# A three-direction selective scan: the third direction in its own order, its last scan in two halves, and small operations moved to GpSimd

### What does this kernel compute?

```python
def selective_scan(u, delta, A, B, C):
    def step(h, inp):
        u_, de_, b_, c_ = inp
        dA = jnp.exp(de_[..., None] * A)
        h = h * dA + (de_ * u_)[..., None] * b_[:, None, :]
        y = jnp.einsum('bdn,bn->bd', h, c_)
        return (h, y)
...
    y = selective_scan(x, delta, A, Bm, Cm)
    y = y + Dp[None, :, None] * x
    return y * silu(z)
...
xz_s = xz.reshape(b, 2 * D_INNER, NSLICES, m).swapaxes(-1, -2).reshape(b, 2 * D_INNER, l)
y_s = mamba_dir(xz_s, ...)
y_s = y_s.reshape(b, D_INNER, m, NSLICES).swapaxes(-1, -2).reshape(b, D_INNER, l)
y = y_f + y_b + y_s
```

### What was edited?

In the third direction the scan's inputs are put into slice order once, by four ScalarE copies during the second direction, into the buffers of the first; inject, Exp and GpSimd's product then run on plain views. The sum of the first two directions is closed after the second one and copied to SBUF by ScalarE; the third has its own sum. TensorE turns the first sum back with 16 fp32 matmuls ahead of the last collect, and adds the third one's transposes through a strided output. The skip term becomes one sum over the directions, made on GpSimd, and 8 matmuls in place of 24. The last scan is cut in two, so that GpSimd multiplies its first half while VectorE scans the second; VectorE multiplies one half, not three. The delta additions and low parts of directions two and three go from VectorE to GpSimd. The gated product and the output projection are ordered by halves of slices.

```diff
-        fold = cv(DI)
-        d_diag = cv(DIRS, DI)
+        skip_sum = cv(HALF)
+        skip_part = cv(HALF)
...
+        def in_order(dr):
+
+            return full[:, ORDER[0] if dr == 2 else dr]
+
+        TURNS = [(q, h) for q in range(2) for h in range(2)]
+        TURN_AFTER = (1, 3, 4, 6)
+        y01 = full[:, 1, DELTA]
+        STEP_HALF = STEP // 2
+
         def product_half(n, h):
 
-            dr = ORDER[-1]
-            to = from_pixels(dr, hc_ring[:, n % RING])
-            a, b = (sliced(dr, ring[:, n % RING]) for ring in (hs_ring, c_ring))
-            return tuple(v[:, :, SLICES // 2 * h:SLICES // 2 * (h + 1)] for v in (to, a, b))
+            return tuple(ring[:, n % RING, half(h)] for ring in (hc_ring, hs_ring, c_ring))
+
+        def by_step_half(a, b):
+
+            return a.rearrange("p (s b m) -> p b s m", s=SLICES, b=2)[:, b]
...
-            def collect(slot, first=False):
-                collect_half(slot, 0, first)
-                collect_half(slot, 1, first).then_inc(S("y_acc"), 1)
-
-            def skip(k, n):
-
-                dr, h, c = ORDER[k], n // 4, n % 4
+            def collect(slot, first=False, last=False):
+                collect_half(slot, 0, first, last)
+                collect_half(slot, 1, first, last).then_inc(S("y_acc"), 1)
+
+            def back_of_two():
+
+                pe.wait_ge(S("scan"), DIRS * NI - 1)
+                for b in range(2):
+                    some = ident.rearrange("p (s b m) -> p b s m", s=2, b=2)[:, b]
+                    for c in range(2 * QUADS):
+                        mm(ps[:, b, STEP * c:STEP * c + STEP], y01[:, P * c:P * c + P], some, start=(c == 0), stop=False, skip_group_check=True)
+
+            def back_of_last(b):
+                pe.wait_ge(S(f"y_turned{b}"), 1)
+                for c in range(QUADS):
+                    m = P // SLICES * c
+                    last = mm(ps[:, b, :].rearrange("p (s m) -> p m s", s=SLICES)[:, m:m + P // SLICES], y_t[:, HALF * b + P * c:HALF * b + P * c + P],
+                              ident, start=False, stop=(c == QUADS - 1), is_transpose=True, skip_group_check=True)
+                last.then_inc(S("y_back"), 1)
+
+            def skip(n):
+
+                h, c = n // 4, n % 4
                 rows = slice(DI * h, DI * h + DI)
-                mm(ps[:, 6 + h, P * c:P * c + DI], u[rows, dr, P * c:P * c + P], d_diag[rows, dr], start=False, stop=False, skip_group_check=True)
+                mm(ps[:, 6 + h, P * c:P * c + DI], skip_sum[rows, P * c:P * c + P], ident[rows, rows], start=False, stop=False, skip_group_check=True)
...
-                    if k or n:
-                        skip(k, n)
-                    if k * NI + n < DIRS * NI - 2:
+                    if k == 1 and 2 <= n < 2 + QUADS:
+                        if n == 2:
+                            pe.wait_ge(S("skip_sum"), 1)
+                        skip(2 * (n - 2))
+                        skip(2 * (n - 2) + 1)
+                    if (k, n) == (DIRS - 1, 0):
+                        pe.wait_ge(S("y01"), 2)
+                    if (k, n) == (DIRS - 1, NI - 2):
+                        back_of_two()
+                    if k * NI + n < DIRS * NI - 1:
                         pe.wait_ge(S("hc"), k * NI + n + 1)
-                        collect(hc_ring[:, n % RING], first=(k == n == 0))
-                    if k == n == 0:
-                        skip(0, 0)
-
-            before, final = (hc_ring[:, n % RING] for n in (NI - 2, NI - 1))
-            pe.wait_ge(S("hc"), DIRS * NI - 1)
-            collect_half(before, 0)
+                        collect(hc_ring[:, n % RING], first=(k in (0, DIRS - 1) and n == 0), last=((k, n) == (1, NI - 1)))
+
+            final = hc_ring[:, (NI - 1) % RING]
+            pe.wait_ge(S("hc"), DIRS * NI)
+            collect_half(final, 0, last=True).then_inc(S("y_half0"), 1)
             pe.wait_ge(S("hc_last"), 1)
-            collect_half(final, 0, last=True).then_inc(S("y_half0"), 1)
-            pe.wait_ge(S("hc_last"), 2)
-            collect_half(final, 1)
-            pe.wait_ge(S("hc_last"), 3)
-            collect_half(before, 1, last=True).then_inc(S("y_half1"), 1)
-            pe.wait_ge(S("c_copied"), DIRS * NI)
+            collect_half(final, 1, last=True).then_inc(S("y_half1"), 1)
...
             open_sum(0)
-            for h in range(2):
-                pe.wait_ge(S(f"y_turned{h}"), 1)
-                for c in range(4 * h, 4 * h + 4):
-                    last = pe.transpose(ps[:, 4 + h, P * (c % 4):P * (c % 4) + P], y_t[:, P * c:P * c + P], ident)
-                last.then_inc(S("y_back"), 1)
+            back_of_last(0)
             open_sum(1)
-            for h in range(2):
-                pe.wait_ge(S("gated"), h + 1)
-                mm(ps[:, 2 + h, :], w_out[:], gated[:, half(h)], start=False).then_inc(S("mamba"), 1)
+            back_of_last(1)
+            for b in range(2):
+                pe.wait_ge(S("gated"), b + 1)
+                for h in range(2):
+                    last = mm(ps[:, 2 + h, :].rearrange("p (s b m) -> p b s m", b=2, m=STEP_HALF)[:, b], w_out[:],
+                              gated[:, HALF * b + TQ * h:HALF * b + TQ * h + TQ], start=False, stop=(b == 1), skip_group_check=True)
+                    if b == 1:
+                        last.then_inc(S("mamba"), 1)
...
-            def steps_done(dr, n):
-                ve.wait_ge(S("ln"), n + 1)
-                ve.wait_ge(S("relu_less"), n + 1)
-                tt(steps[:, dr, DELTA], steps[:, dr, DELTA], ln_e[:, dr], ALU.add).then_inc(S("delta"), 1)
-
             dr = ORDER[0]
-            steps_done(dr, 0)
-            ve.wait_ge(S("delta"), 1)
+            ve.wait_ge(S("ln"), 1)
+            ve.wait_ge(S("relu_less"), 1)
+            own(tt(steps[:, dr, DELTA], steps[:, dr, DELTA], ln_e[:, dr], ALU.add))
+            own.sync()
...
-            def low(dr, n):
-                ve.wait_ge(S("mid"), n)
-                tt(split[0:C, dr], rest[0:C, dr], split[0:C, dr], ALU.subtract).then_inc(S("lo"), 1)
-
             def inject(k, n):
                 dr = ORDER[k]
                 b_rep = bank2(2 * (n % 2))
                 ve.wait_ge(S("b_rep"), k * NI + n + 1)
                 ve.wait_ge(S("full_own"), 2)
-                ve.wait_ge(S(f"full{dr}"), FULL_LOADS[dr])
-                tt(sliced(dr, b_rep), from_pixels(dr, full[:, dr, DU]), sliced(dr, b_rep), ALU.mult).then_inc(S("dbu"), 1)
+                if dr == 2:
+                    ve.wait_ge(S("turned_full"), len(TURNS))
+                else:
+                    ve.wait_ge(S(f"full{dr}"), FULL_LOADS[dr])
+                tt(b_rep, in_order(dr)[:, DU], b_rep, ALU.mult).then_inc(S("dbu"), 1)
 
             def scan(k, n):
                 ve.wait_ge(S("da"), k * NI + (n + 1))
                 past(ve, "hc", k * NI + (n - RING + 1))
                 ve.wait_ge(S("dbu"), k * NI + n + 1)
                 states, decay, add = (turned_round(ORDER[k], v) for v in (hs_ring[:, n % RING], da[:, n % 2], bank2(2 * (n % 2))))
-                ve.tensor_tensor_scan(states, decay, add, 0.0, ALU.mult, ALU.add).then_inc(S("scan"), 1)
+                if (k, n) == (DIRS - 1, NI - 1):
+                    ve.tensor_tensor_scan(states[:, half(0)], decay[:, half(0)], add[:, half(0)], 0.0, ALU.mult, ALU.add).then_inc(S("scan_half"), 1)
+                    ve.wait_ge(S("scan_half"), 1)
+                    ve.tensor_tensor_scan(states[:, half(1)], decay[:, half(1)], add[:, half(1)], states[:, HALF - 1:HALF],
+                                          ALU.mult, ALU.add).then_inc(S("scan"), 1)
+                else:
+                    ve.tensor_tensor_scan(states, decay, add, 0.0, ALU.mult, ALU.add).then_inc(S("scan"), 1)
 
             for k in range(DIRS):
                 for n in range(NI):
                     inject(k, n)
-                    if k == n == 0:
-                        steps_done(ORDER[1], 1)
                     scan(k, n)
-                    if k == 0 and n == DELTA_AFTER:
-                        steps_done(ORDER[2], 2)
-                    if k == 0 and n in LOW_AFTER:
-                        low(ORDER[LOW_AFTER.index(n) + 1], LOW_AFTER.index(n) + 2)
 
             ve.wait_ge(S("scan"), DIRS * NI)
             ve.wait_ge(S("c_copied"), DIRS * NI)
             past(ve, "y_acc", DIRS * NI - RING)
-            for n, h in ((NI - 1, 0), (NI - 1, 1), (NI - 2, 1)):
-                tt(*product_half(n, h), ALU.mult).then_inc(S("hc_last"), 1)
+            tt(*product_half(NI - 1, 1), ALU.mult).then_inc(S("hc_last"), 1)
             ve.wait_ge(S("y_half1"), 1)
             ve.tensor_copy(y_t[:, half(1)], ps[:, 7, :]).then_inc(S("y_turned1"), 1)
             ve.wait_ge(S("zs"), 1)
-            for h in range(2):
-                ve.wait_ge(S("y_back"), h + 1)
-                tt(gated[:, half(h)], ps[:, 4 + h, :], zs[:, half(h)], ALU.mult).then_inc(S("gated"), 1)
+            for b in range(2):
```

(80 more changed lines are left out.)

### What does the profiler show before the change?

One profiled execution on the slowest core, in us unless ns is written; L12 is line 12 of the kernel. 1 busy time (PEld: TensorE's weight loads), 2 busy tenths in 40 slices (PEclk: granted clock), 3 DMA queues, 4 the chain that ended last, 5 costly groups with the idle time before them and its releaser, 6 DMA issues.

```text
span 255.6 us, 3230 instructions; the slowest of 8 cores (251.8 to 255.6 us)
## 1 busy us (share of the span) xinstructions
PE 216.3 (85%) x1117; PEld 137.9 (54%) x1117; DVE 205.4 (80%) x286; ACT 144.0 (56%) x232; POOL 116.8 (46%) x86
## 2 busy tenths in 40 slices
PE   5899984588899999894878969998578995999894
PEld 4788763466565763292545636565354563674330
DVE  2659999445887259998999999999999999486872
ACT  2189700058799417977875555467786872144840
POOL 5238788604676100270577676676564640203000
PEclk9999999979999999977685595579985579799999
DMA  5797000000000000003420600000000000000000
GB/s 116 119 267 155 3 0 1 9 3 1 0 3 3 3 0 3 0 0 82 114 50 11 157 0 0 0 3 0 1 1 0 0 3 0 0 0 0 3 0 10
DMA packets 7597, 7.15 MB, mean 28 GB/s; under 512 B 4660, under 2 KB 5752, under 8 KB 7448
## 3 DMA queue, kind: packets, MB, share of 16 engines
q1 hardware_dynamic: 7432, 6.88, 11.9%
q10 hardware_dynamic: 144, 0.01, 0.0%
HBM read 4.20 MB, written 0.07 MB: 17 GB/s over the span
## 4 chain that ended last, share of the span: by engine, by line
DVE 40%; PE 28%; issue 23%; ACT 4%; DMA 3%; DVEq 1%; POOL 0%; SPq 0%; ACTq 0%
PE ps L422 25%; DVE ps L847 15%; DVE arena L847 13%; DVE arena L1126 3%; PE ps L568 2%; DVE arena L1045 2%; DMA arena<-arena 1%; DMA xh<-in_xh 1%; DVE arena L1065 1%; ACT arena L1317 1%; ACT arena L1294 1%; DVE arena L1063 1%; DVE arena L1057 1%; PE ps L766 1%; DVE small L1022 1%
## 5 line engine op out<-in xcount | busy, mean ns | idle before, releaser
L1450 POOL TENSOR_TENSOR arena<-arena 128x512 f32<-128x512 f32 (+4 forms) x58 | 105.2, 1817 | 95.5 <-DVE arena L1126 29.9
L422 PE MATMUL ps<-arena 128*32 128x128 f32 (+6 forms) x414 | 77.1, 381 | 7.3 <-DVE arena L847 4.3
L422 PEld LDWEIGHTS ps<-arena 128*128 128x128 f32 (+4 forms) x414 | 47.2, 168 | 39.2 <-issue 25.0
L1126 DVE TENSOR_TENSOR_SCAN arena<-arena,ps 128x1024 f32<-128x1024 f32 x24 | 54.9, 2286 | 3.0
L422 PE MATMUL ps<-arena,sel_bc 96*128 96x512 bf16 x96 | 36.4, 517 | 16.2 <-DVE arena L1126 12.6
L1392 ACT ACTIVATE arena<-arena,a_neg 128x1024 f32<-128x1024 f32 x24 | 34.9, 1456 | 19.9 <-DVE arena L1126 18.1
L422 PE MATMUL ps<-cst,arena 128*128 128x128 f32 x192 | 36.2, 347 | 2.9 <-DVE arena L847 2.9
L847 DVE TENSOR_TENSOR ps<-arena,ps 128x1024 f32<-128x1024 f32 (+1 forms) x27 | 37.5, 1390 | 0.9 <-DMA arena<-arena 0.9
L422 PE MATMUL ps<-mean_of 128*128 128x128 f32 x174 | 28.7, 327 | 3.7 <-issue 2.7
L422 PEld LDWEIGHTS ps<-cst,arena 128*128 128x128 f32 x192 | 28.3, 177 | 5.8 <-DVE arena L847 3.7
L422 PEld LDWEIGHTS ps<-mean_of 128*128 128x128 f32 x174 | 26.8, 236 | 7.3 <-issue 5.8
(11 more groups left out here) (159 smaller groups left out, 195.4 us busy)
## 6 DMA issues: line engine op xcount, KB each, us to landing
arena<-arena SPq DMA_DIRECT2D x10, 256.0 KB, 4.0
arena<-in_bias SPq DMA_DIRECT2D x1, 1280.0 KB, 8.4
cst<-in_cst SPq DMA_DIRECT2D x1, 387.5 KB, 4.8
sel_bc<-in_sel_bc SPq DMA_DIRECT2D x1, 384.0 KB
grid<-in_grid SPq DMA_DIRECT2D x1, 384.0 KB, 6.6
arena<-in_woff SPq DMA_DIRECT2D x4, 72.0 KB, 3.6
xh<-in_xh SPq DMA_DIRECT2D x1, 192.0 KB, 3.6
sel_xy<-in_sel_xy SPq DMA_DIRECT2D x1, 192.0 KB, 7.2
```

Source lines behind the costliest of these rows:

```text
L422: return pe.matmul(o, l, r, start=start, stop=stop, **k)
L1126: ve.tensor_tensor_scan(states, decay, add, 0.0, ALU.mult, ALU.add).then_inc(S("scan"), 1)
L1450: return gp.tensor_tensor(o, a, b, op)
```

### How long did it take before?

| what | before |
|---|---|
| median of 3 runs (lowest to highest) | 256.87 us (256.63 to 257.48) |
| the profiled execution: its own time | 257.34 us |
| its span on the slowest core | 255.6 us |
| spans of the 8 cores | 251.8 to 255.6 us |
| VectorE busy | 205.4 us (80%) |
| TensorE busy | 216.3 us (85%) |
| ScalarE busy | 144.0 us (56%) |
| GpSimd busy | 116.8 us (46%) |
| mean granted clock of TensorE, 122 to 210 us | 0.70 to 0.72 of full |

### What was predicted before the run?

The prediction took VectorE to bound the scan stage. Savings of 5.6 + 3.4 + 2.1 us less 2.5 us of charges gave 8.6 us, so 248.3 us, 8 times in 10 between 245.3 and 251.5 us.

### What happened to the run time?

Faster: a run takes 3.7% less time than it did.

| | before | after |
|---|---|---|
| median, us (lowest to highest) | 257.15 (256.63 to 257.48) | 247.81 (247.45 to 247.99) |
| ratio, 95% interval | | 0.9625 (0.960 to 0.9649) |
| spans of the 8 cores in the profiled execution | 251.8 to 255.6 | 242.7 to 245.7 |

What follows compares the result with a forecast made beforehand.

Steps and rivals of the forecast that it cites:

- The three savings: Time removed from VectorE's chain: 5.6 us for injects, 3.4 us for moved preparation, 2.1 us for products behind the last scan.
- The charges: Time added, 2.5 us: 1 us for TensorE's turning matmuls, 1 us for ScalarE's copy, 0.5 us for GpSimd's backlog.
- The injects: Third direction on VectorE: eight injects go from 1.91 to 1.21 us without the slice view, saving 5.6 us.
- Delta additions and low parts moved to GpSimd: First direction: two additions of 0.67 us and two low parts of 1.28 us leave VectorE, 3.9 us, counted as 3.4.
- GpSimd's backlog at the change of direction: GpSimd's arrears around the change of direction, charged at 0.5 us.
- The products behind the last scan: Behind the last scan, three VectorE products of 2.83 us become one of 0.7 us, saving 2.1 us.
- The turning of the first two directions' sum on TensorE: 16 matmuls before the last collect, 4 to 5 us at full clock, about 3.6 us covered; charged 1 us.
- ScalarE's copy of the first sum: The copy waits for TensorE's lagging collects and holds back one decay of the third direction; charged 1 us.
- The way to the other side that was named: TensorE at half clock, last two directions' steps 0.6 us longer, turning uncovered by 4 us: about 258 us; slower had chance 0.04.

### Why was the prediction right, and which terms were off?

It forecast 248.3 us and the kernel took 247.81 us. The main cause of the gain is VectorE's inject in the third direction (the multiplication of B by delta times u ahead of each scan), 1.91 us through the strided view and 1.21 us without it, eight times in a chain that has no gap. With that view put back alone the changed kernel took 253.13 us, 5.3 us of the 9.3 us. The three savings were sized right, 11.1 us together. The charges, 2.5 us, were not: each of the three cost less than was put down, or nothing, and three costs that were not named took 1.8 us; another 0.4 us came off behind the first statistics, for a reason that was not looked into. That the sum came within 0.5 us is in part luck.

- The injects, forecast at 5.6 us: right. The step of inject and scan went from 4.24 to 3.54 us, and the stretch of the scans grew by 5.89 us with the view put back.
- Delta additions and low parts moved to GpSimd, forecast at 3.4 us: right. Between the scans they had cost 2.9 us, and 0.4 us ahead of the first. With all of them back on VectorE the kernel took 252.22 us. The forecast charged 0.5 us for GpSimd's backlog at the change of direction. The backlog cost nothing: on seven cores the steps there kept 3.54 us. The cost lay where none was named. GpSimd's first addition ran beside VectorE's two copies, which went from 1.41 to 3.14 us. That cost 0.9 us: with GpSimd made to wait for the copies the first scan came that much sooner, and the kernel took 246.31 us, 1.5 us less, of which the traces show 0.9 us.
- This clash is the rule of the Trainium skill, "SBUF — State Buffer", section "SBUF: two separate sides": VectorE and GpSimd have one pair of ports in common. A VectorE instruction in a two-port mode, or with two inputs in SBUF against a GpSimd instruction that reads SBUF, needs it, and whichever starts first holds it to its end while the other engine blocks. The traces agree: 1.41 us for the copies alone and 3.14 us beside GpSimd, and 0.67 and 1.93 us for an addition of two SBUF tiles. The two copies and GpSimd's two operations take 1.41 and 2.43 us apart, and side by side 3.76 us from the first start to the last end, about the sum.
- The products behind the last scan, forecast at 2.1 us: right. From the scan's end to the last product's end it was 2.86 us before and 0.72 us after. This is read from the two traces; no run tried it alone.
- Two costs stood nowhere in the forecast. The last scan in two halves takes 2.54 us, not 2.29 us. And behind the products 0.6 us went to the new order: VectorE's two products of the sum with its gate followed each other before, and now the second waits for TensorE's second group of transposes. Core 1, at the full clock in both kernels, before and after:

```profile
217.17 1.29 DVE L847 TENSOR_TENSOR arena<-ps,arena 128x512 f32<-128x512 f32 x2 [0.67 <-PE ps L766]
```

```profile
210.62 0.69 DVE L873 TENSOR_TENSOR arena<-ps,arena 128x512 f32<-128x512 f32 x1 [0.53 <-PE ps L432]
```

- The turning of the first two directions' sum on TensorE, charged at 1 us: the term that was mis-sized. The 16 matmuls took 3.62 us, not the 4 to 5 us estimated for the full clock, and ended before the last scan did. They cost 0.36 us, measured by leaving them out, and that only on cores whose clock stayed full. With them TensorE had work up to the last products, and the granted clock stayed full behind the last scan. Without them TensorE stood idle for 2.31 us, five of eight cores dropped to the half clock, and the kernel took 247.36 us, not told apart from 247.81 us. The whole stretch from the last scan to the statistics lost 1.2 us on a median core, where the forecast had 1.1 us (2.1 less 1): it was made up of 2.1 less 0.36 and less the 0.6 us of the new order. On the slowest core of before, which had passed through it partly at the half clock, it lost 2.8 us.
- ScalarE's copy of the first sum, charged at 1 us: it cost nothing on seven cores. On one, where TensorE was at the half clock at the change of direction, the scans took 1.56 us more. The timeline of that core (core 0) has VectorE wait 0.90 us for TensorE, before the copy, and 0.69 us for ScalarE's decay, which stood behind the copy:

```profile
184.95 1.23 DVE L873 TENSOR_TENSOR ps<-arena,ps 128x1024 f32<-128x1024 f32 x1 [0.90 <-PE ps L432]
...
190.41 2.29 DVE L1154 TENSOR_TENSOR_SCAN arena<-arena,ps 128x1024 f32<-128x1024 f32 x1 [0.69 <-ACT arena L1425]
```

- The way to the other side that was named (TensorE stays at the half clock, every step costs 0.6 us more, and the turning stands uncovered) is real, but mostly in its last part. With 20 small matmuls of zeros added to the scan stage TensorE fell behind at the half clock; nearly all steps kept 3.54 us, and VectorE then waited up to 7.73 us behind the last scan. The kernel took 254.26 us: that much load on TensorE uses up two thirds of the gain. A lighter load gains nothing by itself: the kernel before with 16 of its 24 skip matmuls left out stood at 257.62 us, against 257.74 us.

### What carries over to other kernels?

In a chain on one engine that has no gap, count what each instruction pays for its view and pay for the reordering once on an engine with room; the saving then shows in full. Before work is moved to GpSimd, look at which SBUF work of VectorE runs beside it: here one wait at the right place was worth 1.5 us more, 0.9 us of it seen in the traces. An engine off the chain can fall behind for many steps while their length stays the same, and the debt appears where the cover ends; check there how much work it still has to do.

### What did the runs show of the hardware that was not expected?

- Twenty matmuls that take 0.36 us each at the full clock and 0.62 us at the half clock (from one's start to the next group's) cost 6.4 us in all. In 16 us TensorE, busy throughout at a granted clock of 0.50, recorded 56 matmuls with them; without them it was busy for 13.67 us at 0.98 and recorded 102.
- Less work did not always mean a better clock. After 2.31 us of idling (no turning matmuls, five of eight cores) and 3.31 us (8 skip matmuls in the kernel before) TensorE ran at the half level again in the middle of the busiest stretch, where the kernel that kept it working stayed at the full one on all cores. The kernel before shows the same from core to core: around the end of the last scan cores 0 and 3 idled for 3.24 and 2.46 us, and the next pair of 128x512 matmuls took 1.91 and 1.92 us; on the five cores whose longest idle time there was 0.34 to 0.53 us it took 1.02 us. That the idling is the cause was not isolated.
- VectorE's inject pays 0.7 us for one strided operand of 1024 fp32 values, while GpSimd's product took 2.38 us with its output strided and the same without.
- The Trainium skill, "GPSIMD Engine Reference", section "Engine selection", has GpSimd about twice as slow as VectorE for two inputs. The traces agree: 1.27 against 0.67 us for one operation of 128x512.
